# Expert blocks of picked rows: split-number products from the thirteenth block on, experts' weights split in place, rows fetched further ahead

### What does this kernel compute?

```
scores = softmax(xt @ Wg.T)                    # 16 experts in 4 groups, the best 2 groups stay
topi = top_k(masked scores, 4)                 # 4 experts for each row
h = silu(xt @ W1[e].T) * (xt @ W3[e].T)        # 256 -> 176 numbers, for each expert e
y = sum over the picks of weight * (h @ W2[e].T)
z = (silu(xt @ Ws1.T) * (xt @ Ws3.T)) @ Ws2.T  # shared expert, 352 wide
out = x + y + z
```

### Which lines change?

- Blocks 12 to 46 are no longer multiplied in float32: rows, hidden rows and weights are split into a high and a low float32r part, and each product becomes three of `product3`. Blocks 0 to 11 stay float32.
- The weights of the 16 experts are split during the first 16 blocks, one expert for each block: ACT writes the high part (`expert_high`), DVE the low part in place of the weights (`expert_low`), 1216 numbers in each partition. Experts 12 to 15 come first, then 0 to 11, each behind its own block. Block 16 and all later ones wait for all 16.
- In blocks 12 to 46 ACT also makes `hidden_high`, and DVE makes `hidden_kept` as the low part, and `rows_low`.
- Rows are fetched into 6 buffers instead of 4 and turned two blocks ahead instead of one; `xT` has 3 buffers. ACT takes block_out(i-2) ahead of block_gate(i).
- The hidden rows are padded with zeros to 256 columns, so both transposes are of full width and one copy takes both.
- The one-hot tables are made by 6 DVE instructions instead of 64, the first three ahead of `hidden(J0+4)`; on PE table(0) to table(3) stand between and behind the `down` steps; places and weights go behind the adding of the shared expert.
- Buffers are laid out anew, and the token numbers move to `marks`.

The diff, cut to its core:

```diff
-GATHERS = 4
+GATHERS = 6
+XR = 3
+FP32_BLOCKS = 12
...
-BLOCK_BUFFERS = [("x_rows", [P, GATHERS, DM], F32), ("y_rows", [P, PUTS, DM], F32), ("b_gate", [P, 2, FE], F32),
-                 ("b_hid", [P, 2, FE], F32)]
-PLACE_TABLES = [("t_slot", [P, 4, NT, 16], F32), ("b_xT", [P, 2, DM], F32), ("b_hidT", [P, 2, 2 * P], F32),
-                ("t_tri", [P, 2 * P], BF16), ("t_marks", [P, P + NB1], F16)]
-ADDED = [(f"added{k}", [P, NT, DM], F32) for k in range(3)]
+BLOCK_BUFFERS = [("y_rows", [P, PUTS, DM], F32), ("b_gate", [P, 2, FE], F32), ("b_hid", [P, 2, DM], F32),
+                 ("b_xT_hi", [P, XR, DM], F32R), ("b_xT_lo", [P, XR, DM], F32R),
+                 ("b_hidT_hi", [P, 2, 2 * P], F32R), ("b_hidT_lo", [P, 2, 2 * P], F32R)]
+RAW_BUFFERS = [("unused_before", [P, PUTS * DM + 2 * FE + 2 * DM + XR * DM], F32), ("b_xT", [P, XR, DM], F32),
+               ("unused_between", [P, 4 * P], F32), ("b_hidT", [P, 2, 2 * P], F32)]
+GATHERED = [("x_rows", [P, GATHERS, DM], F32)]
+PLACE_TABLES = [("t_tri", [P, 2 * P], BF16), ("t_marks", [P, P + NB1 + 4 * NT], F16)]
...
+        def whole_products(i):
+
+            return i < FP32_BLOCKS
+
+        def split_at(n):
+
+            return n + FP32_BLOCKS if n < experts - FP32_BLOCKS else n - (experts - FP32_BLOCKS)
+
+        def expert_at(e, at, width):
+
+            return slice((experts - 1 - e) * EXP_W + at, (experts - 1 - e) * EXP_W + at + width)
+
+        def splits_before(i):
+
+            return i - FP32_BLOCKS + 1 if i < experts else experts
...
+                def weights(i, at, width, rows=P):
+
+                    cols = expert_at(i, at, width) if i < experts else bass.ds(own[i] * EXP_W + at, width)
+                    return experts_hi[0:rows, cols], experts_lo[0:rows, cols]
...
                 def block_up(i):
-                    pe.wait_ge(xT_s, i + 1)
                     if i >= 2:
                         pe.wait_ge(hid_s, i - 1)
-                    for k in range(KD):
-                        mm = pe.matmul(gu_bank(i)[:, 0:FW], xT[:, i % 2, k * P:(k + 1) * P], block_weights(i, k * FW, FW),
-                                       start=(k == 0), stop=(k == KD - 1))
+                    if whole_products(i):
+                        pe.wait_ge(xT_s, i + 1)
+                        for k in range(KD):
+                            mm = pe.matmul(gu_bank(i)[:, 0:FW], xT[:, i % XR, k * P:(k + 1) * P],
+                                           experts_w[i][:, k * FW:(k + 1) * FW], start=(k == 0), stop=(k == KD - 1))
+                    else:
+                        pe.wait_ge(xT_lo_s, i - FP32_BLOCKS + 1)
+                        pe.wait_ge(split, splits_before(i))
+                        for k in range(KD):
+                            cols = slice(k * P, (k + 1) * P)
+                            mm = product3(pe, gu_bank(i)[:, 0:FW], (xT_hi[:, i % XR, cols], xT_lo[:, i % XR, cols]),
+                                          weights(i, k * FW, FW), k == 0, k == KD - 1)
...
-                    pe.transpose(hidT_bank(i)[:, 0:P], b_hid[:, i % 2, 0:P], ident[:, :])
-                    pe.transpose(hidT_bank(i)[0:FE - P, P:2 * P], b_hid[:, i % 2, P:FE], ident[:, :]).then_inc(hidT_ps, 1)
+                    for k in range(2):
+                        mm = pe.transpose(hidT_bank(i)[:, k * P:(k + 1) * P], b_hid[:, i % 2, k * P:(k + 1) * P], ident[:, :])
...
+                    for k, rows in ((0, P), (1, FE - P)):
+                        cols = slice(k * P, (k + 1) * P)
+                        at = KD * FW + k * DM
+                        if whole_products(i):
+                            mm = pe.matmul(y, hidT[0:rows, i % 2, cols], experts_w[i][0:rows, at:at + DM],
+                                           start=(k == 0), stop=(k == 1))
+                        else:
+                            mm = product3(pe, y, (hidT_hi[0:rows, i % 2, cols], hidT_lo[0:rows, i % 2, cols]),
+                                          weights(i, at, DM, rows), k == 0, k == 1)
+                    mm.then_inc(y_ps, 1)
...
-                table(0)
-                table(1)
                 pe.wait_ge(slots_kept, 1)
                 down(J0 + 3)
+                table(0)
+                down(J0 + 4)
+                table(1)
                 table(2)
-                down(J0 + 4)
+                down(J0 + 5)
                 table(3)
-                down(J0 + 5)
-                pe.wait_ge(places_ready, 1)
                 pe.wait_ge(sparse.experts_in, 16 * experts)
-                pe.wait_ge(rows_ready, 1)
+                pe.wait_ge(rows_ready, 2)
                 rows_turned(0)
-                pe.wait_ge(shared_back, NT // 2)
+                rows_turned(1)
                 for i in range(NB + 1):
                     if i >= 1:
+                        if i == 1:
+                            pe.wait_ge(shared_back, 2)
                         hidden_turned(i - 1)
                     if i < NB:
                         block_up(i)
-                    if i + 1 < NB:
-                        if i + 1 >= experts:
-                            place_loaded(i + 1)
-                        rows_turned(i + 1)
+                    if i + 2 < NB:
+                        rows_turned(i + 2)
+                    if i + 1 < NB and i + 1 >= experts:
+                        if i + 1 == experts:
+                            pe.wait_ge(places_ready, 1)
+                        place_loaded(i + 1)
                     if i >= 1:
+                        if i == 1:
+                            pe.wait_ge(shared_back, NT // 2)
...
+                    if i >= XR:
+                        act.wait_ge(gu_ps, i - XR + 1)
+                    dst = xT if whole_products(i) else xT_hi
+                    act.activation(dst[:, i % XR, :], xT_bank(i)[:, 0:DM], ACT.Copy).then_inc(xT_s, 1)
...
+                def hidden_high(i):
+                    act.wait_ge(hidT_ps, i + 1)
+                    if i >= 2:
+                        act.wait_ge(y_ps, i - 1)
+                    act.activation(hidT_hi[:, i % 2, :], hidT_bank(i)[:, 0:DM], ACT.Copy).then_inc(hidT_hi_s, 1)
+
                 def block_out(i):
                     act.wait_ge(y_ps, i + 1)
                     if i >= PUTS:
                         act.wait_ge(put[i % PUTS], 16 * (i // PUTS))
                     act.activation(y_rows[:, i % PUTS, :], y_bank(i)[:, 0:DM], ACT.Copy).then_inc(y_s, 1)
 
+                def expert_high(n):
+                    if n == 0:
+                        act.wait_ge(w.down_s, J1)
+                        act.wait_ge(sparse.experts_in, 16 * experts)
+                    cols = expert_at(split_at(n), 0, EXP_W)
+                    act.activation(experts_hi[:, cols], experts_w[split_at(n)][:, :], ACT.Copy).then_inc(split_hi, 1)
+
                 rows_kept(0)
-                for i in range(NB + 1):
+                rows_kept(1)
+                for i in range(NB + 2):
+                    if i >= 2:
+                        block_out(i - 2)
+                    if 1 <= i < NB + 1 and not whole_products(i - 1):
+                        hidden_high(i - 1)
                     if i < NB:
                         block_gate(i)
-                    if i + 1 < NB:
-                        rows_kept(i + 1)
-                    if i >= 1:
-                        block_out(i - 1)
+                    if i + 2 < NB:
+                        rows_kept(i + 2)
+                    if i < experts:
+                        expert_high(i)
...
-                def table_parts():
-
-                    for k in range(picks):
-                        for t in range(NT):
-                            i = k * NT + t
-                            dve.tensor_scalar(values[:, k, t, :], marks[:, P:P + NB], slot_b[:, k, t:t + 1], const("token")[:, i:i + 1],
-                                              ALU.is_equal, ALU.mult)
-                            ins = dve.tensor_scalar(lanes[:, k, t, :], marks[:, 0:P], slots[:, k, t:t + 1], None, ALU.is_equal)
-                        ins.then_inc(table_part, 1)
+                    step(dve.tensor_scalar(block_h[:, :, :], slot_b[:, :, :], -MAGIC, None, ALU.add))
+                    step(dve.scalar_tensor_tensor(lane_h[:, :, :], block_h[:, :, :], float(-P), slots[:, :, :], ALU.mult, ALU.add))
+
+                def block_marks():
+
+                    v = values[:, :, :, :].rearrange("p k t b -> p (k t) b")
+                    which, token = (a.unsqueeze(2).to_broadcast([P, picks * NT, NB])
+                                    for a in (block_h[:, :, :].rearrange("p k t -> p (k t)"), marks[:, P + NB:P + NB + picks * NT]))
+                    step(dve.tensor_tensor(v, marks[:, P:P + NB].unsqueeze(1).to_broadcast([P, picks * NT, NB]), which, ALU.is_equal))
+                    step(dve.tensor_tensor(v, v, token, ALU.mult))
+
+                def lane_marks(k):
+
+                    dve.tensor_tensor(lanes[:, k, :, :], marks[:, 0:P].unsqueeze(1).to_broadcast([P, NT, P]),
```

(42 more changed lines are left out.)

74 lines of the change are left out of this document (38 added, 36 removed).

### What does the profiler show before the change?

One profiled execution on the slowest core, in us unless ns is written; L12 is line 12 of the kernel. 1 busy time (PEld: TensorE's weight loads), 2 busy tenths in 40 slices (PEclk: granted clock), 3 DMA queues, 4 the chain that ended last, 5 costly groups with the idle time before them and its releaser, 6 DMA issues.

```text
span 820.3 us, 11776 instructions
## 1 busy us (share of the span) xinstructions
PE 723.9 (88%) x3806; PEld 536.9 (65%) x3806; DVE 545.5 (66%) x1125; ACT 417.6 (51%) x918; POOL 389.3 (47%) x334
## 2 busy tenths in 40 slices
PE   7698868999999987999999999999786998888860
PEld 3244433798888876899989898897675555444430
DVE  5899999653433377888988888888887222222226
ACT  2887764343444337777766676776520333233330
POOL 0599876244765534444432323223242565555530
PEclk9699999999999999999999999999996999999995
DMA  4646411211346202112010060000680122222227
GB/s 138 272 165 245 167 52 52 65 39 33 112 135 219 77 1 72 43 55 72 26 65 14 20 235 2 1 2 20 211 312 26 65 84 77 72 77 72 80 68 244
DMA packets 38821, 77.63 MB, mean 95 GB/s; under 512 B 5345, under 2 KB 20394, under 8 KB 37738
## 3 DMA queue, kind: packets, MB, share of 16 engines
q1 hardware_dynamic: 34088, 64.42, 22.8%
q0 software_dynamic: 4512, 12.33, 5.0%
q10 hardware_dynamic: 162, 0.14, 0.1%
HBM read 59.08 MB, written 17.79 MB: 94 GB/s over the span
## 4 chain that ended last, share of the span: by engine, by line
PE 39%; DMA 10%; DVE 6%; issue 4%; POOL 2%; ACT 2%; SPq 0%; DVEq 0%; POOLq 0%; ACTq 0%
DMA x_rows<-norm_rows,f_rows_i 8%; PE psum L2245 6%; PE psum L152 6%; PE psum L154 5%; PE psum L153 5%; PE psum L2234 4%; PE psum L1746 3%; PE psum L2257 3%; PE psum L1762 2%; PE psum L1725 2%; DVE x L2093 2%; PE psum L1761 1%; POOL expert_rows L1894 1%; DMA norm_rows<-xn 1%; POOL f_h_lo L1875 1%
## 5 line engine op out<-in xcount | busy, mean ns | idle before, releaser
L1179 PE MATMUL psum<-xT_hi,w_ring 128*128 128x512 f32 x272 | 91.2, 395 | 1.0 <-ACTq L280 0.7
L2382 ACT ACTIVATE a_p_exp<-psum,a_nmax 128x256 f32<-128x256 f32 x128 | 59.6, 471 | 56.4 <-DVE a_nmax L2551 56.4
L2481 POOL TENSOR_TENSOR a_rr<-a_ss,eps 128x8 f32<-128x8 f32 x32 | 6.6, 205 | 156.9 <-DVE a_ss L2532 156.9
L636 POOL TENSOR_TENSOR m_dbu<-m_du,m_b_all 128x1024 f32<-128x1024 f32 x31 | 73.9, 2410 | 11.6 <-DVE m_du L722 9.1
L1894 POOL DMA_INDIRECT expert_rows<-y_rows,f_puts_i x47 | 46.4, 987 | 63.0 <-ACT y_rows L1852 63.0
L730 DVE TENSOR_TENSOR_SCAN m_hst<-psum,m_dbu 128x1024 f32<-128x1024 f32 x32 | 72.9, 2278 | 0.0
L1746 PE MATMUL psum<-experts,b_xT 128*128 (+1 forms) x188 | 66.8, 480 | 0.6 <-DVE x L2065 0.6
L1315 POOL TENSOR_TENSOR f_h_lo<-f_hid,f_h_hi 128x512 fp32r<-128x512 f32 x34 | 44.0, 1295 | 44.9 <-ACT f_h_hi L1289 44.1
L382 PE MATMUL psum<-m_hc,ident 128*128 128x512 f32 x128 | 63.6, 620 | 0.0
L2245 PE MATMUL psum<-a_kT,a_qT 128*128 128x256 f32 x256 | 60.6, 379 | 1.4 <-ACT a_kT L2374 1.4
L2071 DVE COPY b_hidT<-psum 128x128 f32<-128x128 f32 x47 | 13.7, 291 | 69.6 <-PE psum L1755 69.6
(11 more groups left out here) (297 smaller groups left out, 2162.5 us busy)
## 6 DMA issues: line engine op xcount, KB each, us to landing
experts<-in_experts SPq DMA_DIRECT2D x16, 608.0 KB, 8.7
m_b_all<-b_rows SPq DMA_DIRECT2D x8, 1024.0 KB, 5.6
w_raw<-in_moe SPq DMA_DIRECT2D x20, 384.0 KB, 3.2
k_raw<-m_side SPq DMA_DIRECT2D x16, 256.0 KB, 2.0
a_keys<-k_raw SPq DMA_DIRECT2D x16, 256.0 KB, 2.6
norm_rows<-xn SPq DMA_DIRECT2D x8, 512.0 KB, 8.0
added<-expert_rows SPq DMA_DIRECT2D x16, 256.0 KB, 5.3
fold_in<-in_w_fold SPq DMA_DIRECT2D x8, 384.0 KB, 3.3
```

Of the source, the lines that this page charges most:

```text
L636: pool.tensor_tensor(dbu[:, k % DBU_RING, :, :], du[:, h, :, :], b_all[:, n:n + 1, :].to_broadcast([P, G, HALF]), ALU.mult).then_inc(dbu_r ...
L1179: mm = pe.matmul(dst, a[part], b[of], start=(k == 0 and i == 0), stop=(k == KD - 1 and i == 2), skip_group_check=True)
L2382: ins = act.activation(pe_[:, n % 2, m, :], bank(hh)[:, tile * L:(tile + 1) * L], ACT.Exp, bias=nmax[:, n % 2, m:m + 1], accum_out=rsum[:, ...
```

### How long did it take before?

| | us |
|---|---|
| median of 3 runs | 821.87 (819.78 to 822.83) |
| the profiled execution | 822.08, of it 820.3 span |
| the three layers before the last | to about 585 |
| shared expert and tables | about 585 to 631 |
| loop over blocks, from the first block_up to the last block_out | 631.35 to 794.9 |
| read back, add, store | to 820.3 |

### What did the forecast say?

Late fetches, a turn of 6.3 to 7.7 us over 2 blocks, were taken as the bound. -26.7 + 0.8 + 1.5 - 2.0 = -26.4 us takes 822.08 to 795.7, median 795.5; 8 in 10 range 786 to 807.

### Faster or slower?

The edit saved 3.1% of the run time.

The changed kernel takes 795.6 us (median of 4 runs, 794.8 to 797.48) beside 821.42 (median of 4, 819.78 to 822.83): a ratio of 0.969, 95% interval 0.9663 to 0.9716. The profiled execution took 797.48 us, of it 795.5 span, where that of before had 822.08 and 820.3.

The account below looks back on a forecast made before the run.

Parts of the forecast that it names:

- Fetching ahead: Block loop: 6 buffers spread the fetch turn of 6.3 to 7.7 us over 3 blocks, 2.1 to 2.6 each.
- Rival (2): Loop: fetches stay late, deciding from 4.5 us on; at 5.5 us a block takes 3.0, +10.5, 806 us; chance 0.10.
- The cover for the added steps of ACT and DVE: Split blocks: added steps take 1.45 us beside PE's 1.64, a cover 0.2 us thin.
- Split blocks: Blocks 16 to 45: 2.65 us each instead of 3.54, between PE sums of 2.26 and 2.74; -26.7 us.
- Blocks 2 to 15: Splitting the experts on ACT and DVE makes these 14 blocks 3.25 us each instead of 3.19; +0.8 us.
- Block 16: Waits for the last expert_low, at 4.77 us from block_up(15) instead of 3.25; +1.5 us.
- The tables: Ahead of the loop: fewer DVE instructions bring the first block_up 2.0 us earlier, between 4.6 earlier and 0.4 later.
- The end: End of the last block: left as is, ACT's added step and the shorter products weighing the same within 0.5 us.
- Rival (1): Blocks 2 to 15: DVE's expert_low and POOL's issues shut each other out, +7 to +11, 803 to 807 us; chance 0.18.
- Rival (4): Blocks 16 to 46: register addresses pace split products; at 0.30 us each a block takes 4.15, 840 us; chance 0.04.
- Rival (5): Whole kernel: the waits move and the total stays; chance 0.03.
- rival (3): Better: POOL's 2.57 holds, marks lie clear of POOL, blocks 2 to 15 take 3.1; 788 us; chance 0.15.

Follow-up runs that it names:

- e1: The changed kernel with 5 row buffers instead of 6, nothing else; 842.3 us, ratio 1.0233.
- e12: The kernel before with one number changed, 5 fetch buffers instead of 4; 796.65 us, ratio 0.9697.
- e2: The changed kernel with all 47 blocks in float32 and nothing split, still 6 buffers; 794.0 us, ratio 0.9668.
- e4: The changed kernel with expert_high made one block earlier on ACT; 794.0 us, ratio 0.9653.
- e6: The changed kernel with expert_low cut to 16 of its 1216 numbers, products taking the high part instead; 787.53 us, ratio 0.96.
- e5: The changed kernel with all blocks float32, nothing split, and all down products over 128 weight rows, 6 buffers; 782.94 us, ratio 0.9535.
- e13: e5 with 7 buffers and the register load ahead of rows_turned on PE; 779.78 us, ratio 0.9488.

### Why was the prediction right, point by point?

- **The total.** Predicted were 795.5 us and -26.4 from the profiled execution; measured were 795.6, and 797.48 - 822.08 = -24.6 in the profiled ones. Medians fell by 25.8. The likeliest case came true, inside its own 790 to 801. That the median fits to 0.1 us is luck: its four executions went from 794.8 to 797.48, and the parts below miss by -0.6 to +1.85 us and cancel in part. The mechanism is what can be called right, and that with the wrong share described below.
- **Fetching ahead: right.** The fetch turn over 3 blocks, 2.1 to 2.6 each, is hidden behind PE. e1, with the turn over 2 blocks, brings the waits back (26 times), and e12 shows the same rule on the kernel before. Rival (2), a fetch that stays late, didn't occur: the longest fetch of blocks 16 to 45 took 4.1 us, and it was to decide from 4.5 on. The cover for the added steps of ACT and DVE, 0.2 us by the sum, held too; PE waited for hidden_kept once there, 0.15 us.
- **Split blocks: right, 2.65.** -26.51 against -26.7. I chose 2.65 as lying above POOL's sum and near the upper PE sum. It is PE's sum alone. In PE's timeline of one block: block_up 1.05 (699.28 to 700.33; taken as 1.09), rows_turned 0.32 (0.27), block_down 1.08 (1.10), hidden_turned 0.19 (0.28), together 2.64. The 0.28 for the change of weight rows, moved over from float32, holds: between starts the last 128-row product takes 0.21, the first 48-row one 0.22 and the last 0.20, where 0.12 would be the distance of 256 columns, 0.27 in all. The parts furthest off are hidden_turned, 0.09 too high, and rows_turned, 0.05 too low. The forecast of 2.65 was a choice between 2.26 and 2.74, so that it fits to 0.01 is luck as well.

```profile
700.65 0.38 PE L157 MATMUL psum<-experts_hi,b_hidT_hi 128*128 x1
...
700.87 0.28 PE L158 MATMUL psum<-experts_lo,b_hidT_hi 128*128 x1
...
700.98 0.28 PE L159 MATMUL psum<-experts_hi,b_hidT_lo 128*128 x1
...
701.19 0.38 PE L157 MATMUL psum<-experts_hi,b_hidT_hi 48*128 x1
...
701.41 0.28 PE L158 MATMUL psum<-experts_lo,b_hidT_hi 48*128 x1
...
701.53 0.27 PE L159 MATMUL psum<-experts_hi,b_hidT_lo 48*128 x1
...
701.73 0.44 PE L1791 MATMUL psum<-ident,b_hid 128*128 128x128 f32 x2
```

- **The step with the wrong share.** The arithmetic put the whole 26.7 on one line, "split products, 2.65 instead of 3.54". It could have been divided: float32 at 2.83 to 2.89 already brings 30 x (3.54 - 2.83) = 21.3, and splitting adds 5.4 (measured against e2: 5.2), which it then gives back in blocks 2 to 15, the wait for the last expert_low included (6.6 against e2). The numbers to see this (2.89 and 3.25) stood in the prediction, side by side; what was missing was the question what the fetch lead brings alone. e2 and e12 answer it: all.
- **Blocks 2 to 15: right.** A turn of two blocks through ACT and DVE, 3.25 taken; 3.255 measured over blocks 2 to 11, and 46.27 / 14 = 3.31 over all 14, which hold the wait of the next point. Its parts were near: expert_low 1.43 (1.46 taken), expert_high starting 1.9 behind block_up (2.03 taken). e4 and e6 show both halves of that chain.
- **Block 16: 1.5 taken for the wait for the last expert_low.** PE waited 1.16 there. Blocks 2 to 15 and this wait cost +1.66 together where I had +2.3, and the first two blocks +0.26 where I had nothing.
- **The tables: -2.46, taken -2.0** out of 0.4 to 4.6. The distance to the first block_up is 20.5 to 20.7 in all 11 kernels with the new tables, whatever their loop, and 23.1 in both with the old ones. The marks came out as bounded: hidden(J0+5) at 618.85, within 616.9 to 619.5, and 10.4 us passed from there to the first block_up, within 9.9 to 11.5. Delays went both ways, though I had them on DVE alone. In the timelines of DVE and POOL, a marks instruction took 2.69 instead of 1.72, and hidden_lo 2.04 instead of 1.29:

```profile
609.27 1.72 DVE L2088 TENSOR_TENSOR t_values<-t_marks,f_block_h 128x1504 f16<-128x1504 f16 x1
611.02 2.69 DVE L2089 TENSOR_TENSOR t_values<-t_values,t_marks 128x1504 f16<-128x1504 f16 x1
...
610.09 2.04 POOL L1944 TENSOR_TENSOR f_h_lo<-f_hid,f_h_hi 128x512 fp32r<-128x512 f32 x1 [5.00 <-ACT f_h_hi L1870]
```

  1504 numbers of 16 bits in 1.72 us is no faster than 1024 in 1.23: the repeated inputs have no double rate, as the page VectorE: DVE Perf Modes of the Trainium skill has it for a step that isn't 1 (Mode 2×_1P).
- **The end: wrong by 1.85.** I had it within 0.5. From block_up(46) to the start of the last scatter it is 3.22 instead of 3.10, but POOL's last issue to the transfer's start is 2.45 instead of 1.38 (2.22 + 0.23 at 767.29 in the chain), and the reading back starts and lands later. e2 and e12, without split products, lose 0.85 to 1.0 here as well, e5 and e13 nothing. I can't say what decides it.
- **Rival (1), DVE and POOL shutting each other out: half true.** POOL is delayed, DVE isn't: expert_low took 1.43 in the mean of 16, scatters 1.25 and 1.86 in turn. The price I gave (2.57 + 1.46 = 4.03 for a block) took the whole instruction as lost; what was lost is only what remained of expert_low when the issue began. Measured, POOL needs 1.24 + 1.86 + 2 x 0.97 + 4 x 0.30 = 6.24 for two blocks, and the turn of 6.53 covers it. So the mechanism was there and the cover held, by 0.3 us.
- **Rival (4), products paced by a register address: false.** Products of 352 columns start 0.16 apart with fixed addresses (670.04 to 670.20) and with register addresses (683.78 to 683.94). Rival (5), no effect, is gone with the total, and rival (3), 788, with the 3.255 and 2.65 of its blocks.

### What carries over to other kernels?

When a fetch is issued by the same queue as a write that waits for a result, count its turn in blocks: (issue wait + flight + use) divided by the blocks between the buffer's reuse. Compare this with what each engine needs for a block, and try the one-number edit first: one buffer more in the kernel before took 27 us off the loop, and the rewrite with split products 25. Each part of a change that has a bound of its own deserves its own sum; here the sum of "fetch ahead alone" would have told that splitting pays 0.18 us a block later and costs 0.43 a block earlier. An operation over fewer rows isn't cheaper on PE by itself: here going from 128 to 48 weight rows and back cost 0.27 us a block, while a product over 48 rows started its follower after 0.12 us, as one over 128 did.
